# The prologue of a state-space and local-attention layer: first weights rounded on the way into SBUF, dependent work placed a beat later, SSM product begun in the first attention stage

### What is the reference?

```python
xn = layernorm(x)                       # x: [8, 2048, 1024], float32
y = ssm_scan(tanh(a), b * xn)           # y[t] = tanh(a) * y[t-1] + b * xn[t]
ssm = einsum('btd,ed->bte', y, w_out) + b_out
h = xn
for l in range(2):                      # each layer:
    s = shift_token(h)                  # half of the columns one token later
    q, k, v = split(s @ wqkv[l], 3)     # 8 heads of 64
    q, k = rotary_xpos(l2norm(q) * qs[l], l2norm(k) * ks[l])
    h = h + local_attention(q, k, v) @ wo[l]      # window of 512, and the one before
    s = layernorm(shift_token(h)) * g[l] + b[l]
    p, r = split(s @ w1[l] + b1[l], 2)            # 2730 columns each
    h = h + (p * gelu(r)) @ w2[l] + b2[l]
out = x + ssm + h
```

### What does the change do?

The first four weight blocks (QKV and output projection of layer 0) are loaded by GpSimd's queue from float32 straight into SBUF as bf16 and are then stored to DRAM from there, for the later units; `w_out` has no copy any more. The constants come on ScalarE's queue, the x tiles first on SyncE's. In the beats the transposes of x, the mask and the division of attention stand a beat later. The SSM scans begin in the first attention stage; the seven first SSM products stand in it too, the others one in each beat of the second. A scan's carry is an operation apart. The W1 and W2 copies of layer 0 are issued at other places. (The list of DVE is moved in the same way as those of PE and ACT; of it the attention stages are shown.)

```diff
 def sp_wq(k, s, g, r):
...
+    if r == 0 and g == 1:
+        s.wait_ge(k.pc_wqo[0][2], 16)
...
+def sp_wq_keep(k, s, r):
+    s.wait_ge(*wq_ready(k, 0, r))
+    dst = bass.AP(k.b_wqo.tensor, r * WQN, [[4096, 128], [1, 4096]])
+    s.dma_start(out=dst, in_=k.wq[:, r % 2, :]).then_inc(k.pc_wqo[0][r], 16)
...
 def sp_program(k, s):
...
-    sp_wq(k, s, 0, 2)
     for tb in range(12, NT):
         sp_x(k, s, tb)
     sp_tab(k, s, 1)
-    s.wait_ge(k.pc_wout, 16)
-    s.dma_start(out=k.big[:, 6144:10240].bitcast(BF16), in_=bass.AP(k.b_wout.tensor, 0, [[8192, 128], [1, 8192]])).then_inc(k.ld_wout, 16)
+    sp_wq_keep(k, s, 2)
     sp_wq(k, s, 1, 0)
     sp_wq(k, s, 1, 2)
-    sp_wq(k, s, 1, 3)
+    sp_wq_keep(k, s, 3)
     sp_wq(k, s, 2, 0)
...
 def pe_program(k, t):
-    for tb in range(5):
+    for tb in range(4):
         pe_x(k, t, tb)
     for a in range(15):
         if a < 12:
             pe_qkv(k, t, 0, a)
+            pe_x(k, t, a + 4)
         if 3 <= a < 11:
             pe_tp(k, t, 0, a - 3)
-        if a < 11:
-            pe_x(k, t, a + 5)
...
+        if b >= 15:
+            pe_ssm(k, t, b - 15)
...
-        for n in range(b * 4 // 3, (b + 1) * 4 // 3):
-            pe_ssm(k, t, n)
+        pe_ssm(k, t, 7 + b)
+        if b == 23:
+            pe_ssm(k, t, 31)
...
 def act_program(k, a):
...
-        if 8 <= b < 16:
-            act_ln_apply(k, a, 0, b - 8)
+        if b >= 17:
+            act_ln_apply(k, a, 0, b - 17)
...
 def dve_program(k, v):
...
     for b in range(22):
+        p, tt = divmod(b - 1, 5)
+        if b >= 1 and p < 4 and tt < 4:
+            dve_mask(k, v, 0, p, tt)
         p, tt = divmod(b, 5)
-        if p < 4 and tt < 4:
-            dve_mask(k, v, 0, p, tt)
+        if tt == 1 and p >= 1:
+            dve_od(k, v, 0, p - 1)
...
+        if b < 3:
+            dve_scan(k, v, 2 * b)
+            dve_scan(k, v, 2 * b + 1)
...
         if b >= 14:
-            dve_scan(k, v, b - 14)
...
+            dve_scan(k, v, b - 6)
...
     for b in range(24):
...
-        if b < 4:
-            dve_scan(k, v, 8 + 2 * b)
-            dve_scan(k, v, 9 + 2 * b)
-        if 6 <= b < 10:
-            dve_scan(k, v, 16 + 2 * (b - 6))
-            dve_scan(k, v, 17 + 2 * (b - 6))
-        if 12 <= b < 16:
-            dve_scan(k, v, 24 + 2 * (b - 12))
-            dve_scan(k, v, 25 + 2 * (b - 12))
+        if b < 16:
+            dve_scan(k, v, 16 + b)
...
+def pool_wq_direct(k, g, r):
+    if r >= 2:
+        g.wait_ge(k.mm_q, 4 if r == 2 else 20)
+        g.wait_ge(k.pc_wqo[0][r - 2], 16)
+    for i in range(4):
+        src = bass.AP(k.d_wqo.tensor, r * WQN + i * 1024, [[4096, 128], [1, 1024]])
+        g.dma_start(out=k.wq[:, r % 2, i * 1024:(i + 1) * 1024], in_=src).then_inc(k.ld_wd[r % 2], 16)
...
 def pool_program(k, g):
...
-    g.wait_ge(k.ld_x[3], 16)
-    for r in range(3):
-        pool_wqo(k, g, 0, r)
...
+    g.wait_ge(k.ld_x[1], 16)
+    pool_wq_direct(k, g, 0)
+    pool_wq_direct(k, g, 1)
...
     for i in range(8):
         pool_ri(k, g, 0, i)
-        if i == 1:
-            pool_wqo(k, g, 0, 3)
-            pool_round(k, g, k.b_wout, k.d_wout, 0, WO1, k.pc_wout)
-        if i == 5:
+        if i == 4:
+            pool_wq_direct(k, g, 2)
             pool_w1(k, g, 0, 0)
     pool_tab(k, g, 1)
+    pool_wout(k, g)
     pool_w1(k, g, 0, 1)
+    for n in range(6):
+        pool_y(k, g, n)
     for i in range(8):
         pool_ri(k, g, 1, i)
-        if i == 3:
+        if i < 2:
+            pool_y(k, g, 6 + i)
+        if i == 2:
             pool_w1(k, g, 0, 2)
-    for n in range(16):
-        pool_y(k, g, n)
+    pool_wq_direct(k, g, 3)
     pool_w1(k, g, 0, 3)
-    for n in range(16, 32):
+    for n in range(8, 16):
         pool_y(k, g, n)
     pool_w2(k, g, 0, 0)
+    for n in range(16, 24):
+        pool_y(k, g, n)
     pool_w2(k, g, 0, 1)
+    for n in range(24, 32):
+        pool_y(k, g, n)
```

More of the change, by code:

```diff
@@ L148, in __init__ @@
         self.b_wqo = internal('wqo_b', [NL * 4 * WQN], BF16)
-        self.b_wout = internal('wout_b', [WO1], BF16)
         self.b_w1 = internal('w1_b', [NL * W1PN], BF16)
@@ L192, in sem @@
             return st.enter_context(nc.semaphore(name))
+        self.ld_cols = sem('ld_cols')
+        self.ld_id = sem('ld_id')
         self.ld_const = sem('ld_const')
+        self.ld_qsk = sem('ld_qsk')
         self.ld_x = [sem(f'ld_x{i}') for i in range(4)]
@@ L199, in __init__ @@
         self.ld_wq = [sem(f'ld_wq{i}') for i in range(2)]
+        self.ld_wd = [sem(f'ld_wd{i}') for i in range(2)]
         self.ld_w = [sem(f'ld_w{i}') for i in range(4)]
@@ L205, in __init__ @@
         self.pc_wqo = [[sem(f'pc_wqo{l}{r}') for r in range(4)] for l in range(NL)]
-        self.pc_wout = sem('pc_wout')
         self.pc_w1 = [[sem(f'pc_w1{l}{r}') for r in range(4)] for l in range(NL)]
@@ L405, in sp_wq @@
         s.wait_ge(k.mm_q, (g - 1) * 12 + 12)
+    if r == 0 and g == 1:
+        s.wait_ge(k.pc_wqo[0][2], 16)
     if r == 1 and g >= 2:
         s.wait_ge(k.mm_o, (g - 1) * 8 + 8)
+        if g == 2:
+            s.wait_ge(k.pc_wqo[0][3], 16)
     if r == 2:
@@ L414, in sp_wq, with wq_ready @@
     s.dma_start(out=k.wq[:, r % 2, :], in_=src).then_inc(k.ld_wq[r % 2], 16)
[L417 to L420, removed]
+def sp_wq_keep(k, s, r):
+    s.wait_ge(*wq_ready(k, 0, r))
+    dst = bass.AP(k.b_wqo.tensor, r * WQN, [[4096, 128], [1, 4096]])
+    s.dma_start(out=dst, in_=k.wq[:, r % 2, :]).then_inc(k.pc_wqo[0][r], 16)
+def wq_ready(k, g, r):
+    i = max(g - 1, 0) * 2 + r // 2 if r % 2 == 1 else g * 2 + r // 2
+    return (k.ld_wd[r % 2], 64 * (i + 1)) if i < 2 else (k.ld_wq[r % 2], 16 * (i - 1))
 def sp_tab(k, s, g):
@@ L487, in sp_program @@
 def sp_program(k, s):
[L488 to L497, removed]
+    s.dma_start(out=k.cols[:], in_=k.d_cols).then_inc(k.ld_cols, 16)
+    for tb in range(4):
+        sp_x(k, s, tb)
     sp_tab(k, s, 0)
-    for tb in range(4, 8):
+    for tb in range(4, 10):
         sp_x(k, s, tb)
[L501 to L504, removed]
+    sp_wq_keep(k, s, 0)
     sp_x(k, s, 10)
     sp_x(k, s, 11)
-    sp_wq(k, s, 0, 2)
+    sp_wq_keep(k, s, 1)
     for tb in range(12, NT):
@@ L561, in pe_x @@
     if tb == 0:
-        t.wait_ge(k.ld_const, 6 * 16)
+        t.wait_ge(k.ld_id, 16)
     t.wait_ge(k.a_xn, tb + 1)
@@ L575, in pe_ssm @@
     if n == 0:
-        t.wait_ge(k.ld_wout, 16)
+        t.wait_ge(k.ld_wout, 4 * 16)
         t.wait_ge(k.a_v, 8)
@@ L591, in pe_qkv @@
     if i == 0:
-        t.wait_ge(k.a_ca, g * 8 + 8)
         if g == 1:
@@ L598, in pe_qkv @@
     if tb == 0:
-        t.wait_ge(k.ld_wq[r % 2], wq_count(g, r))
+        t.wait_ge(*wq_ready(k, g, r))
     if 3 <= i < 11:
@@ L605, in pe_qkv @@
     for kt in range(8):
+        if i == 0:
+            t.wait_ge(k.a_ca, g * 8 + kt + 1)
         ins = t.matmul(k.qbank(g, i), k.stgA[:, kt, tb * 128:(tb + 1) * 128], w[:, kt * 512:(kt + 1) * 512], start=kt == 0, stop=kt == 7)
@@ L611, in pe_tp @@
     t.wait_ge(k.v_qp, g * 8 + i + 1)
+    if g == 0 and i == 0:
+        t.wait_ge(k.ld_const, 3 * 16)
     if i >= 1:
@@ L660, in pe_wo @@
     if m == 0:
-        t.wait_ge(k.ld_wq[1], wq_count(g, 3))
+        t.wait_ge(*wq_ready(k, g, 3))
         t.wait_ge(k.a_exp, sidx(g, 3, nst(g) - 1) + 1)
@@ L980, in act_ln_step, with act_program @@
         act_ln_rstd(k, a, n)
-def act_tick(k, a, x):
-    if x < NT:
-        act_bn_rstd(k, a, x)
[L987 to L997, removed]
+def act_program(k, a):
+    a.dma_start(out=k.ident32[:], in_=k.d_ident32).then_inc(k.ld_id, 16)
+    a.dma_start(out=k.identb[:], in_=k.d_identb).then_inc(k.ld_const, 16)
+    a.dma_start(out=k.qsk[:], in_=bass.AP(k.d_qsk.tensor, 0, [[0, 128], [1, NL * 256]])).then_inc(k.ld_qsk, 16)
+    a.dma_start(out=k.ones[:], in_=k.d_ones).then_inc(k.ld_const, 16)
+    a.dma_start(out=k.mask[:], in_=k.d_mask).then_inc(k.ld_const, 16)
+    a.wait_ge(k.ld_cols, 16)
+    a.activation(k.ah[:], k.cols[:, CA:CA + 8], AF.Tanh).then_inc(k.a_tanh, 1)
+    for x in range(4):
+        act_bn_rstd(k, a, x)
+        if x >= 1:
+            act_xn(k, a, x - 1)
+        if x >= 2:
+            act_ue(k, a, x - 2)
+    act_xn(k, a, 3)
+    act_ue(k, a, 2)
+    act_ue(k, a, 3)
     for kt in range(8):
         act_cast_a(k, a, 0, kt)
+    act_bn_rstd(k, a, 4)
+    act_xn(k, a, 4)
+    act_bn_rstd(k, a, 5)
     for s in range(15):
-        act_tick(k, a, 6 + s)
+        if 5 + s < NT:
+            act_xn(k, a, 5 + s)
         if s < 8:
@@ L1005, in act_program @@
             act_v(k, a, 0, s - 8)
+        if 6 + s < NT:
+            act_bn_rstd(k, a, 6 + s)
+        if 4 + s < NT:
+            act_ue(k, a, 4 + s)
         if 3 <= s < 11:
@@ L1014, in act_program @@
             act_r(k, a, 0, p - 1)
+        if b >= 16:
+            act_ys(k, a, b - 16)
         if b < 3:
@@ L1030, in act_program @@
             act_r(k, a, 1, p - 1)
-        act_ln_step(k, a, 0, b)
-        for n in range(b * 4 // 3, (b + 1) * 4 // 3):
-            act_ys(k, a, n)
```

(122 more changed lines are left out.)

### What does the profiler show before the change?

The page is one execution under the profiler, slowest core; times in us unless marked ns, Lnnn a source line. Parts: engine busy times, 40 slices in busy tenths (PEclk is TensorE's granted clock), DMA queues, the critical chain, the costliest instruction groups (busy, mean ns, idle before and its releaser), DMA issues.

```text
span 1665.5 us, 22125 instructions; the slowest of 8 cores (1645.1 to 1665.5 us)
## 1 busy us (share of the span) xinstructions
PE 1456.8 (87%) x7040; PEld 648.4 (39%) x7040; DVE 725.3 (44%) x1350; ACT 623.5 (37%) x878; POOL 262.6 (16%) x211
## 2 busy tenths in 40 slices
PE   1456586769989998999899989998999899999898
PEld 1232232224434443444344434443444344544444
DVE  2352776235534453446344633464346435342222
ACT  3445454333353434452335244423542353220110
POOL 2232444202110111012101210030003002020220
PEclk8777898889999999999999999999999999999999
DMA  9798723595596458845896578554244426666673
GB/s 166 164 199 138 150 58 89 90 190 148 161 158 143 130 146 171 169 135 152 174 176 153 152 171 169 150 144 136 88 127 139 123 81 177 176 224 199 173 236 118
DMA packets 107728, 251.59 MB, mean 151 GB/s; under 512 B 33508, under 2 KB 43108, under 8 KB 103648
## 3 DMA queue, kind: packets, MB, share of 16 engines
q1 hardware_dynamic: 64720, 206.07, 42.6%
q0 software_dynamic: 42896, 44.12, 20.5%
HBM read 281.51 MB, written 56.61 MB: 203 GB/s over the span
## 4 chain that ended last, share of the span: by engine, by line
PE 72%; DMA 9%; DVE 8%; issue 5%; ACT 4%; SPq 0%; DVEq 0%; ACTq 0%; POOL 0%; POOLq 0%
PE psF L726 20%; PE psF L706 15%; PE psF L709 15%; PE psX L606 7%; DMA big<-w_b 4%; PE psX L667 3%; PE psF L606 2%; PE psX L636 2%; DVE big L1105 2%; DMA wq<-wqo_b 2%; PE psX L655 2%; PE psF L655 1%; DVE tmp L1164 1%; DMA ssm<-big 1%; ACT tmp L940 1%
## 5 line engine op out<-in xcount | busy, mean ns | idle before, releaser
L726 PE MATMUL psF<-big 128*128 128x512 bf16 (+1 forms) x1408 | 349.7, 390 | 7.6 <-DMA big<-w_b 7.6
L706 PE MATMUL psF<-stgF,big 128*128 128x512 bf16 (+1 forms) x1408 | 335.7, 382 | 15.9 <-DMA big<-w_b 15.4
L709 PE MATMUL psF<-stgF,big 128*128 128x512 bf16 (+1 forms) x1408 | 333.6, 380 | 0.0
L1246 DVE SCALAR_TENSOR_TENSOR big<-psF,cols,gel 128x512 bf16<-128x512 f32 (+1 forms) x176 | 132.1, 751 | 387.6 <-PE psF L709 301.5
L940 ACT ACTIVATE tmp<-psX,ebias 128x1024 bf16<-128x1024 f32 (+3 forms) x152 | 158.9, 1046 | 153.8 <-PE psX L636 153.5
L966 ACT ACTIVATE gel<-psF,cols 128x512 bf16<-128x512 f32 (+1 forms) x176 | 120.1, 683 | 253.8 <-PE psF L706 253.1
L709 PEld LDWEIGHTS psF<-stgF,big 128*128 128x128 bf16 (+1 forms) x1408 | 138.3, 98 | 167.0 <-issue 2.1
L726 PEld LDWEIGHTS psF<-big 128*128 128x128 bf16 (+1 forms) x1408 | 127.8, 99 | 192.2 <-issue 77.1
L706 PEld LDWEIGHTS psF<-stgF,big 128*128 128x128 bf16 (+1 forms) x1408 | 135.7, 98 | 171.1 <-issue 24.9
L1215 DVE TENSOR_TENSOR tmp<-tmp,mask 128x256 bf16<-128x256 bf16 (+1 forms) x152 | 54.7, 360 | 265.7 <-ACT tmp L940 265.2
L1424 POOL TENSOR_SCALAR ri<-ss 128x8 f32<-128x8 f32 x64 | 16.4, 257 | 830.6 <-DVE ss L1174 789.3
(11 more groups left out here) (121 smaller groups left out, 1336.5 us busy)
## 6 DMA issues: line engine op xcount, KB each, us to landing
big<-w_b SPq DMA_DIRECT2D x336, 256.0 KB
big<-w_b SPq DMA_DIRECT2D x64, 672.0 KB
wq<-wqo_b SPq DMA_DIRECT2D x30, 1024.0 KB, 7.8
w_b<-w1p POOLq DMA_DIRECT2D x8, 2730.0 KB, 71.4
w_b<-w2p POOLq DMA_DIRECT2D x4, 2730.0 KB, 73.4
big<-x SPq DMA_DIRECT2D x16, 512.0 KB, 12.7
wqo_b<-wqo POOLq DMA_DIRECT2D x8, 1024.0 KB, 28.8
wq<-x SPq DMA_DIRECT2D x4, 2048.0 KB, 13.0
```

The source lines that it names most:

```text
L706: ins = t.matmul(k.psF[0:ln, b + 1, :], w[:, (8 + kt) * ln:(9 + kt) * ln], k.stgF[:, f % 2, kt, :], start=kt == 0, stop=kt == 7)
L709: ins = t.matmul(k.psF[0:ln, b, :], w[:, kt * ln:(kt + 1) * ln], k.stgF[:, f % 2, kt, :], start=kt == 0, stop=kt == 7)
L726: ins = t.matmul(k.psF[:, m % 2, :], k.wring(n)[0:ln, j * 128:(j + 1) * 128], k.hid(j)[0:ln, :], start=j == 0, stop=j == NJ - 1)
L1246: v.scalar_tensor_tensor(k.hid(j)[0:ln, :], k.psF[0:ln, 2 * (j % 2), :], k.cols[0:ln, col:col + 1], k.gel[0:ln, j % 2, :], ALU.add, ALU.mu ...
```

### What were the times without the change?

| | before |
|---|---|
| median of 3 runs (range) | 1668.5 us (1666.8 to 1852.52) |
| the profiled execution | 1667.04 us |
| its span on the slowest core, core 7 | 1665.5 us |
| spans of the 8 cores | 1645.1 to 1665.5 us |
| TensorE (PE) busy | 1456.8 us, 87% of the span |
| DVE, ACT, POOL busy | 725.3, 623.5, 262.6 us |

### Faster or slower?

New time over old: 0.9833, so faster.

| | before | after |
|---|---|---|
| lowest run of each | 1666.8 us | 1638.75 us |
| median of the runs after | | 1641.03 us |
| ratio to before, 95% interval | | 0.9833 (0.9817 to 0.9848) |
| the profiled execution, its span | 1667.04 us, 1665.5 us | 1641.92 us, 1640.4 us |
| TensorE busy | 1456.8 us, 87% | 1437.9 us, 88% |

The kernel became 1.7% faster, some 28 us (0.0167 of 1668.5 us).

A forecast was written before the change was run, and what follows sets the result against it. The prologue, before the first FF product at 350.3 us, was taken as bound by chains between engines and transfers, not TensorE. 15 + 12 - 10 + 25 + 10 = 52 us off 1668.5 us gave 1616 us, range 1582 to 1648 us.

The forecast's parts named there:

- First weights: Start to first QKV product at 56.05 us: weights rounded straight into SBUF and x loaded earlier start it about 15 us sooner.
- QKV stage: Transposes wait 54.4 us for the normalised tile; a beat between statistics, normalisation and transpose removes some 12 us.
- First attention stage: Ends near 206 us; fourth weight block behind three large W1 copies in saturated queues, so 10 of 27 us given back.
- Second attention stage: 215.75 to 339.01 us: eight scans and seven SSM products leave, waits of scores for the exponential shrink; 25 us less.
- FF start: Two waits for W1 tiles, 13.1 and 18.8 us, beside W2 copies that now start earlier with idle queues: 10 us less.
- The way to the other side: Strongest counter-case: fourth block late in its full queue, output projection held 30 us, W2 copies beside other work; near 1655 us.

### Why was the prediction right about the direction and wrong about the size?

The prediction was 1616 us, a sum of 52 us out of five terms; 28 us were measured. The range, 1582 to 1648 us, held the time; the likeliest outcome, faster by over 2%, did not come.

**Main cause of the measured time.** The change won 105 us in the other stages of the prologue (27.5 + 18.1 + 1.3 + 48.5 + 9.8, from the events on TensorE) and lost 76.1 us in the first attention stage; of the 29.1 us left, some 28 us (1.7%) reached the end. The loss is a fourth weight block that could be used only 85.5 us after its issue, because W1 copies stood ahead of it in GpSimd's queue. Shown: with the second and third W1 copies behind the block, and nothing else changed, SyncE went on 12.5 us after the issue, the output projection started at 172.7 instead of 236.9 us, and the kernel took 1589.2 us (0.953 of before, 0.9511 to 0.955).

**First weights, -15 forecast, -27.5 measured: right, too small.** The transposes that stand ahead of the first product ended at 25.3 us (21.32 + 3.93 in the timeline) instead of 44.1 us (42.18 + 1.94): x comes ahead of the constants, and four tiles stand there instead of five, of which the fourth ended at 39.9 us before. The wait of 11.9 us for the weights went as well. The prediction priced the weights and little of the x tiles. No run parts the two.

**QKV stage, -12 forecast, -18.1 measured: right, from a price read too wide.** The prediction took its 12 us out of 54.4 us in which transposes wait for the normalised tile, but in the timeline 35.2 us of these stand ahead of the first QKV product, in the stretch that was forecast apart. Inside the QKV stage the waits fell from 19.2 to 2.4 us; a wait of 7.6 us for the third weight block came in. What else made the 18.1 us wasn't parted.

**First attention stage, "I give back 10 us of the 27 there": the step that failed.** The mechanism was named: the fourth block behind three W1 copies in saturated queues. The size was wrong, 76.1 us instead of 10. The DMA view of the kernel before gave W1 copies 62.3 us from issue to landing in the prologue, and the block was to be issued behind three of them; that row was at hand, and the 10 us were worked out from none. With the second and third W1 copies behind the block the first stage took 85.0 us (172.72 - 87.72), 10.7 us more than before, about what had been given back: the cost left out is that of these two copies. The change also issued the four W1 copies closer together, from 58.5 to 130.5 us instead of from 99.3 to 239.2 us, and they now took 84.3 us. The DMA views of the prologue before and after (KB of one, median us from issue to landing):

```profile
w_b<-w1p POOLq DMA_DIRECT2D x4, 2730.0 KB, 62.3
...
w_b<-w1p POOLq DMA_DIRECT2D x4, 2730.0 KB, 84.3
```

The second half of the step was missed altogether: the prediction let the block hold only the output projection. It held SyncE's list, that held the SSM store, the store held ScalarE's copy, and the copy held TensorE, for 71.3 us. With the first three stores ahead of the block's own store the kernel took 1620.1 us, and the projection waited for the block until 216.2 us: of the delay 20.7 us were list order. With the seven SSM products behind the projection it took 1627.7 us, some 10 us less than with the change by the ratios to before. "SSM product begun in the first attention stage" was, as ordered, a cost, because it brought the store's wait to TensorE sooner.

**Second attention stage, -25 forecast, -48.5 measured: right, for half of the reason.** The prediction counted fewer scans and products and a better spread; the waits of scores for the exponential did shrink, from 20.4 to 3.1 us in the prologue. It overlooked the ring between VectorE and ScalarE, in which the mask waits for the exponential, the layer norm stands behind mask and scans, the apply waits for the layer norm and the next exponential stands behind the apply: 7.47 us in one beat of the trace. In the kernel before, moving the layer norm alone behind the scans shortened the stage from 123.3 to 99.8 us and the kernel to 0.9864 (0.9835 to 0.9893). In the changed kernel the ring stays broken if one of its cuts is undone: with the mask back in its beat the stage took 79.3 us, with the layer norm back 81.4 us, and the ratios of the kernel to before were 0.9847 and 0.9852, against 0.9833 with the change, inside the intervals. So moving the layer norm is worth much alone and little beside the other cuts. How much fewer scans and products are worth wasn't measured. With the two W1 copies behind the fourth block, and so beside this stage, it took 91.2 us: some 16 of the 48.5 us were there only while the block was late.

**FF start, -10 forecast, -9.8 measured: right.** The waits of 13.1 and 18.8 us for W1 tiles left the chain. The long wait in the first stage did not pay for this: with the two W1 copies behind the block that wait was 20.3 us, and the same stretch took 37.6 us (309.98 - 272.40) beside 37.5 us with the change. In the kernel before with the layer norm alone moved, whose weight copies are issued as before, it took 47.1 us, with both waits in it (12.5 and 18.9 us).

**The way to the other side,** a fourth block that lands late, holds the projection for 30 us and leaves the time near 1655 us, named the right mechanism. That the projection started 30.5 us later than before (236.94 against 206.47) is luck: TensorE waited 71.3 us, and the two stages ahead had won 45.6 us. The time was lower than 1655 us because the stages around it won more than forecast.

### What carries over to other kernels?

A transfer on a queue with work ahead of it can cost the backlog and not its own length, here 85.5 instead of 12.5 us: read the landing time of what stands ahead, and issue what the next stage needs before bulk copies whose user is far off. Before an operation with a late input is put into an in-order list, read what stands behind it in that list and who waits for that; here the store of a copy that was read again some 180 us later (stored at 213.8, loaded at 396.4 us) held up TensorE. Where two engines wait for each other in every beat, look for the ring in both timelines: one cut may give much, and a further one little.

### What did the runs show of the hardware?

GpSimd's queue took 85.5 us for the fourth block, of 1 MB. For the third, a load of the same kind issued at 56.3 us ahead of all W1 copies, SyncE went on 15.3 us after the issue (71.64 - 56.32). And while two W1 copies were under way (issued at 58.5 and 77.2 us, 73.0 and 79.5 us to landing), SyncE's queue brought another block of 1 MB in 13.2 us. The chain of waits after (start us, length us, what):

```profile
84.54 13.17 DMA wq<-wqo_b
```

So it was mainly the place in one queue that was slow, and not each transfer; that the first W1 copy took 73.0 us, and 56.9 us with the second and third moved away from behind it, shows that the load behind a transfer counts too. The page "DMA: Bandwidth & Descriptors" of the Trainium skill says, under "Queues, rings and completion order", that a DMA engine takes turns between the queues it has work for, and, under "Two DMAs through the same engine are not ordered", that within one queue of an engine the descriptors start in order. Both agree with these traces: 13.2 against 85.5 us between queues, and 12.5 us for the block with two copies less ahead of it.

The granted clock followed the stalls. In the windows view after, the stretch of the wait and the second stage behind it (columns as above):

```profile
245.00:319.70 74.70, 64.26 (x345) 27.12 (x346) 52.92 (x78) 53.78 (x77) 32.23 (x18) 0.99 0.40 96
160.00:236.90 76.90, 5.62 (x22) 2.14 (x20) 4.15 (x6) 2.90 (x5) 5.73 (x4) 0.53 0.93 136
```

TensorE was granted 0.53, near the lower of its two levels (1.2 of 2.4 GHz), in a stretch in which it worked 5.6 of 76.9 us, and 0.99 behind it; the same stage of before had 0.89. Its SSM products took 0.236 us each there (47.21 us for 200 matmuls) against 0.266 us before (67.98 us for 256), so by estimate about 6 us (200 x 0.03) of the 48.5 us came by the clock, if the clock made the whole of this difference.
